# Loading and converting the smallest piece first in a multi-hot embedding kernel

### What is the reference?

```python
decades = _norm_rows(d @ W_dec, jnp.sum(d, axis=1))      # 12 columns
movies = m @ W_mov                                       # 7500
decades = _norm_rows(decades, jnp.sum(m, axis=1))
categories = _norm_rows(c @ W_cat, jnp.sum(c, axis=1))   # 32
persons = _norm_rows(p @ W_per, jnp.sum(p, axis=1))      # 12500
companies = _norm_rows(q @ W_com, jnp.sum(q, axis=1))    # 2500
return jnp.concatenate([decades, movies, categories, persons, companies], axis=1)
```

### What was edited?

The short load is issued first, then the mixed load, then the two head pieces and the ring; before, head piece 0 came first, then the mixed and the short load. `UNITS`, the order in which ScalarE converts and TensorE multiplies, changes alike: C, A and B, head 0, head 1, ring. TensorE's wait for the masks moves ahead of its loop, and the matmul that opens the movie sums moves from chunk B to chunk C.

```diff
-MIXED_AFTER = 0
 N_PIECES = len(PIECES)
-UNITS = []
+UNITS = [("C", 0, 1), ("AB", 0, 2)]
 for _i, _p in enumerate(PIECES):
     UNITS += [(_i, c, min(UNIT, _p.n - c)) for c in range(0, _p.n, UNIT)]
-    if _i == MIXED_AFTER:
-        UNITS += [("AB", 0, 2), ("C", 0, 1)]
...
+            sp.dma_start(short[:], x_short).then_inc(short_loaded, 16)
+            sp.dma_start(mixed[:], x_mixed).then_inc(mixed_loaded, 16)
             for i in range(N_PIECES):
...
                 load(i)
-                if i == MIXED_AFTER:
-                    sp.dma_start(mixed[:], x_mixed).then_inc(mixed_loaded, 16)
-                    sp.dma_start(short[:], x_short).then_inc(short_loaded, 16)
...
-                return sum_by_quarter(movie_sum_ps, idx, movie_rows[:], opens=True)
+                return sum_by_quarter(movie_sum_ps, idx, movie_rows[:])
...
-                return sum_by_quarter(movie_sum_ps, idx, ones[0:C_ROWS, 0:1])
+                return sum_by_quarter(movie_sum_ps, idx, ones[0:C_ROWS, 0:1], opens=True)
...
+            pe.wait_ge(masks_set, 6)
             for u, (i, c, n) in enumerate(UNITS):
                 pe.wait_ge(converted, u + 1)
                 idx = unit_floats(u)
                 if i == "AB":
-                    pe.wait_ge(masks_set, 6)
```

### Where does the old version spend its time?

How to read it: one execution, slowest core, us unless ns; L and a number is a source line. 1 busy time by engine, 2 the same in 40 slices (tenths; PEclk the granted TensorE clock), 3 DMA queues, 4 the chain that set the end, 5 groups by cost and what they waited for, 6 DMA issues and landing times.

```text
span 133.3 us, 2704 instructions
## 1 busy us (share of the span) xinstructions
PE 112.3 (84%) x1172; PEld 71.8 (54%) x1172; DVE 91.0 (68%) x71; ACT 88.3 (66%) x94; POOL 4.6 (3%) x13
## 2 busy tenths in 40 slices
PE   0089999989798797887978879799799799999990
PEld 0057656646355463454634536366577567866670
DVE  0227199975748558485584855949989998799962
ACT  3285191957759568495685955949659598798920
POOL 8500000000000000000000000000000000000000
PEclk9999959999999999999999999999999999959999
DMA  4999999999999999999999999999999999999802
GB/s 122 404 451 426 409 425 443 437 426 426 420 415 437 443 432 420 420 420 432 437 436 420 417 432 412 437 436 426 415 432 425 429 420 416 413 412 409 329 14 79
DMA packets 4940, 52.83 MB, mean 396 GB/s; under 512 B 561, under 2 KB 1201, under 8 KB 1985
## 3 DMA queue, kind: packets, MB, share of 16 engines
q1 hardware_dynamic: 4784, 52.53, 93.8%
q10 hardware_dynamic: 144, 0.13, 0.3%
HBM read 52.01 MB, written 0.66 MB: 395 GB/s over the span
## 4 chain that ended last, share of the span: by engine, by line
DMA 52%; PE 41%; ACT 3%; DVE 1%; issue 0%; ACTq 0%
DMA ring<-x_piece 48%; PE emb_ps_movie L314 15%; PE emb_ps_person L314 13%; PE movie_sum_ps L326 4%; DMA head<-x_piece 4%; PE emb_ps_company L314 4%; ACT floats L249 3%; PE sum_ps_person L314 3%; PE decade_ps L334 1%; PE category_ps L314 1%; PE sum_ps_company L314 1%; PE decade_ps L326 0%; DVE result_decade L305 0%; DVE inverse L269 0%; DVE is_zero L267 0%
## 5 line engine op out<-in xcount | busy, mean ns | idle before, releaser
L249 ACT CAST floats<-ring 128x1024 f32<-128x1024 int32 (+1 forms) x86 | 81.2, 1012 | 33.3 <-DMA ring<-x_piece 32.7
L292 DVE TENSOR_TENSOR running_person<-running_person,ring 128x1536 f32<-128x1536 f32 x23 | 40.4, 1758 | 22.0 <-DMA ring<-x_piece 20.8
L314 PE MATMUL emb_ps_person<-floats,ring 128*64 128x256 f32 x368 | 45.2, 386 | 8.4 <-ACT floats L249 8.4
L314 PEld LDWEIGHTS emb_ps_person<-floats,ring 128*64 128x64 f32 x368 | 24.9, 138 | 26.9 <-ACT floats L249 16.2
L314 PE MATMUL emb_ps_movie<-floats,ring 128*64 128x256 f32 x232 | 29.2, 399 | 1.4 <-ACT floats L249 1.4
L314 PEld LDWEIGHTS emb_ps_movie<-floats,ring 128*64 128x64 f32 x232 | 16.1, 142 | 9.6 <-ACT floats L249 2.2
L292 DVE TENSOR_TENSOR running_late<-running_late,ring 128x1536 f32<-128x1536 f32 (+2 forms) x13 | 16.5, 1266 | 2.3 <-DMA ring<-x_piece 0.7
L314 PE MATMUL sum_ps_person<-floats,ones 128*64 128x256 f32 (+1 forms) x96 | 14.4, 379 | 0.0
L292 DVE TENSOR_TENSOR running_movie<-running_movie,ring 128x1536 f32<-128x1536 f32 x7 | 12.3, 1759 | 1.1 <-DMA ring<-x_piece 0.5
L314 PE MATMUL emb_ps_person<-floats,head 128*64 128x256 f32 x20 | 4.4, 601 | 7.1 <-ACT floats L249 7.1
L292 DVE TENSOR_TENSOR running_company<-running_company,ring 128x1536 f32<-128x1536 f32 x4 | 7.0, 1758 | 4.1 <-DMA ring<-x_piece 3.8
(11 more groups left out here) (62 smaller groups left out, 41.9 us busy)
## 6 DMA issues: line engine op xcount, KB each, us to landing
ring<-x_piece SPq DMA_DIRECT2D x17, 2304.0 KB, 21.7
ring<-x_piece SPq DMA_DIRECT2D x2, 1440.0 KB, 16.1
head<-x_piece SPq DMA_DIRECT2D x2, 1152.0 KB, 6.9
ring<-x_piece SPq DMA_DIRECT2D x1, 1728.0 KB, 19.0
ring<-x_piece SPq DMA_DIRECT2D x2, 864.0 KB, 13.3
ring<-x_piece SPq DMA_DIRECT2D x1, 1152.0 KB, 12.7
mixed<-x_mixed SPq DMA_DIRECT2D x1, 640.0 KB, 6.7
ring<-x_piece SPq DMA_DIRECT2D x1, 576.0 KB, 13.3
```

Source lines behind the costliest of these rows:

```text
L249: nc.scalar.copy(unit_floats(u)[:, 0:n * BATCH], indices(i, c, n)).then_inc(converted, 1)
L292: nc.vector.tensor_tensor(total, total, indices(i, c, n), ALU.add).then_inc(summed, 1)
L314: last = nc.tensor.matmul(ps[h * FACTORS:(h + 1) * FACTORS, :], w, idx[:, h * HALF:(h + 1) * HALF], start=start, stop=stop)
```

### What were the times without the change?

| What | Value |
|---|---|
| Median of 3 runs (lowest to highest) | 134.95 us (134.89 to 134.96) |
| Profiled execution: time / span | 135.15 us / 133.3 us |
| TensorE matmul busy | 112.3 us (84%) |
| VectorE busy | 91.0 us (68%) |
| ScalarE busy | 88.3 us (66%) |
| Load queue's share of 16 DMA engines | 93.8%, 52.53 MB |
| Chain that ended last | DMA 52%, PE 41%, ACT 3%, DVE 1% |
| Ring loads of 2304 KB, issue to landing | 21.7 us (median of 17) |

### What did the forecast say?

The prediction took the kernel to be bound by its load stream, one queue carrying 52.5 MB at about 420 GB/s. It added an empty 0.35 us to 134.95 us, giving 135.30 us, range 134.90 to 135.70.

### Did it help?

The edit hardly moved the run time (+0.21%).

| | Before | After |
|---|---|---|
| Median (lowest to highest), 12 runs each | 134.9 us (134.76 to 135.27) | 135.25 us (134.82 to 135.6) |
| Ratio to before, 95% interval | | 1.0021 [1.0013, 1.0028] |
| Profiled execution: time / span | 135.15 us / 133.3 us | 135.05 us / 133.3 us |

The change costs 0.28 us by the ratio and 0.35 us by the medians, 0.2%, and the interval lies wholly above 1. The two profiled executions do not show it in their spans: that of before took 0.25 us more than its median, that of after 0.2 us less than its own. So the size is read from the timed runs, and the traces only show where the time goes.

The account below looks back on a forecast made before the run.

Parts of the forecast that it names:

- the gap: Start of the load stream: empty for 0.44 - 0.09 = 0.35 us between the 36 KB load and the mixed load.
- The step that the sum rests on: Load stream to kernel end: VectorE and the last store follow the landings, so a shift moves the end by as much.
- The forecast's way to no loss: Stream start: part of the 1.63 us belongs to the first transfer alone, mixed data follow at once; 134.95 us.
- The engines' order: Middle of the span: TensorE begins earlier, VectorE later, but both have idle time there, so neither reaches the end.
- A drop that vanishes: Granted clock near the end: VectorE's adds keep a vanished drop from paying; a longer one adds up to about a microsecond.
- The backlog of 72 matmuls: Tail: TensorE is backlogged through 72 matmuls while VectorE adds without a pause for 12.63 us after the 116.5 us landing.
- 1.63 us after the first issue: Stream start before the change: data began to flow at about 2.36 us, from 0.27 MB moved in the first 3 us.

### Why was the prediction right?

- **The main cause.** The change made the kernel 0.28 us slower (ratio 1.0021 [1.0013, 1.0028]), since its first load is so small that the DMA engines run short of data until the next is issued; a part of the loss is single DMA engines that this order of loads leaves behind (next point). The 36 KB go out at 0.74 us and the next load at 1.18 us, and in the DMA records of the changed kernel that next load's first packet starts at 2.23 us, where the first packet of the kernel before starts at 1.75. That the order of the loads costs the time, and not the work behind it, is shown: with the new order of the loads alone the kernel took 135.28 us against 134.91, with the engines' new order alone 134.89. That a gap costs time is shown by three runs. A second 36 KB load in front took 135.8 us. The old order with nothing but a start 0.40 us later took 135.31 us against 134.88. The changed kernel with its 640 KB load issued at 0.73 us from a second queue took 134.99 us, which is more than half of the loss recovered.
- **The size, in part by luck.** The forecast put the gap at 0.44 us between two issues less 0.09 us of transfer, 0.35 us, and so 135.30 us; the median is 135.25. The step that the sum rests on, that a delay of the stream reaches the end whole, holds: a start 0.40 us later, with nothing else changed, cost 0.36 to 0.43 us. But the 0.35 us is not all gap. In the profiled executions of the changed kernel and of the kernel with the new order of the loads alone, the 16 DMA engines stood on average only 0.07 and 0.27 us later than in the kernel before when they brought the piece that VectorE waits for at 116.5 us. The last engine, with which the piece lands, had fallen a further 0.18 and 0.51 us behind the others. The forecast had no term for such a lag. Gap and lag together came to 0.25 and 0.78 us in these two executions and to 0.28 us in the timed runs, near the 0.35 us that it put down for the gap alone.
- **The forecast's way to no loss.** It was that the small load takes upon itself part of the time from issue to data. It did not: the first packet of the load behind it started 1.05 us after that load's issue (1.18 to 2.23 us), and in the kernel before the first packet of all started 1.02 us after its issue (0.73 to 1.75 us).
- **The engines' order is free.** The forecast had TensorE begin earlier and VectorE later without an effect, because both have idle time later. With the engines' new order alone the kernel took 134.89 us (ratio 0.9998 [0.9989, 1.0007]), even with TensorE's first matmul at 8.75 us, 1.68 us later than before. For VectorE, the changed kernel with its 640 KB on a second queue shows it: the first piece that VectorE adds landed at 8.02 us in place of 5.94, and the kernel took 134.99 us.
- **The granted clock near the end.** A drop that vanishes was not to pay. In the profiled run of the kernel before, the clock stood at 0.50 (1.2 GHz) between 117 and 119 us, in that of the changed kernel at 1.00 (2.4 GHz). In that one pair the drop did cost: VectorE waited 0.97 us for TensorE's last sums, against 0.73 us, which hid the delay of the landings. The backlog of 72 matmuls that the forecast read from the trace before belongs to that drop as well: at the full clock TensorE waited 0.59 us for ScalarE in the same stretch. Nothing shows that the drop sets the medians: timed runs of the kernel before with a mean granted clock of 0.952 took 134.8 to 135.09 us, those with 0.998 took 134.89 and 134.91. A mean does not say, though, where in the span the clock fell.
- **A reading that was too simple.** Data was said to begin to flow 1.63 us after the first issue. In the windows of the kernel before, the DMA engines are busy earlier than that but slow, as its two rows between 1 and 3 us show (the last two columns are DMA share and GB/s):

```profile
1.00:2.00 1.00, 0.00 (x0) 0.00 (x0) 0.00 (x0) 1.00 (x1) 0.94 (x4) 1.00 0.78 101
2.00:3.00 1.00, 0.00 (x0) 0.00 (x0) 0.00 (x0) 0.01 (x1) 1.00 (x2) 1.00 0.45 166
```

  The start is a ramp and not a dead time followed by full speed: the first packet starts 1.02 us after its issue, and the first eight packets of 9 KB took 1.1 to 1.4 us each, where most later ones took 0.35 us. The sum did not use the 1.63 us, only the difference between two issues.
- **What stays open.** How the loss divides between the gap and the lag of single engines is known from two executions only, and they differ. Timed runs differ as much: the changed kernel took from 134.82 to 135.6 us and the kernel with the new order of the loads alone from 134.8 to 135.61, while the old order with a start 0.40 us later stayed between 135.13 and 135.35. About 0.1 us (ratio 1.0009 [1.0, 1.0018]) may be left when the gap is filled. Why one order of loads leaves the 16 DMA engines less even than another, no run shows.

### What carries over to other kernels?

Where one load queue is busy to the end of the kernel, the time of its first large issue is part of the time: put first a load whose transfer lasts longer than one issue (0.44 us here; by estimate some 185 KB at 420 GB/s), or issue it from another queue beside the small one. That alone is not enough, and the order should be timed: 640 KB first with 36 KB behind it took 136.87 us, while 1152 KB first with the 640 KB and then the 36 KB behind it took 134.9. An engine that starts earlier gained nothing here, since it has idle time later. Differences of 0.2% cannot be read from one profiled execution of each kernel, since here the two profiled ones stood in the opposite order to the medians.

### What did the runs show of the hardware that was not expected?

- **A load lands with the slowest of the 16 DMA engines, and one left behind stays behind.** With the 640 KB load first and the 36 KB load second, one engine reported its share of the next piece 1.6 us after the other fifteen. From there on the last engine stood at least 0.98 us behind the next in every piece up to the one that lands at 118.96 us. The kernel took 136.87 us (135.57 to 137.28) against 134.91. The Trainium skill, "DMA: Bandwidth & Descriptors", section "Why a DMA increments its semaphore by 16 and not by 1", says that the engines finish independently and that only the full 16 mean that all data has landed; the sixteen times of each load in these traces agree.
- **Reading instructions holds up one DMA engine.** In the kernel before, the DMA view of the stretch from 15 to 19 us has one packet of instructions (queue and kind: packets, MB, share of 16 engines):

```profile
q1 hardware_dynamic: 108, 1.70, 99.5%
q8 instruction: 1, 0.02, 1.7%
```

  1.7% of 16 engines for 4 us is 1.1 us of one engine; the packet starts at 18.91 us. For the ring piece that lands next, fifteen engines reported between 21.16 and 21.63 us, and the last at 22.94 us, 1.3 us behind. With the engines' new order alone the packet came at 23.08 us, and there the same piece has no engine behind (15th at 21.52 us, last at 21.64), while the next piece has (27.14 and 28.51). So the packet is what sets the engine back, though the trace does not name the engine. The profile has nine such packets over the span. After the third of them, at the piece that lands at 55.98 us in the kernel before, three engines stand over 1.1 us behind the other thirteen. So the first packet moves the landings and the later ones do not, unless they hit the engine that is already last: with the 640 KB load first, the last engine's lag went from 0.98 to 2.55 us after the packet at 69.46 us.
- **Small loads are not small at the head of a stream.** A load of 36 KB, 0.09 us of transfer at the full rate, cost 0.28 us in front of all others, and a second one in front of it some 0.5 us more.
